# Column sums at the head of a group, and linear(3) ahead of signed(2), in a two-stage conditional residual kernel

## The chip, the cores and the metric

The kernel runs on one core of one Trainium2 chip. The metric is the device time of one execution in microseconds. A profiled execution also gives a span, from its first to its last instruction; the profile page and the trace tell of that span.

## The reference, cut to what matters

The input x is 32 samples of 32 tokens by 512 features, in float32.

```
x1  = x + (x @ W.T + b) + coeff[b] * (x @ sign[b])     sign[b] = 2*mask[b] - 1, 512 x 512 for each sample
out = x1 + weights[cond[b]].T @ x1                     a 32 x 32 matrix on the token axis of each sample
```

The masks are 32 int32 matrices of 512 by 512, 1 MB each, and nearly all of the traffic. `cond` picks one of 16 matrices for each sample. A negative index counts from the end.

## The kernel before, in words

A group is four samples (BG = 4, four times 32 tokens are 128 rows), and there are eight groups. The identity parts of both stages are folded into the weights: 1 is added on W^T's diagonal (`wT`) and on the diagonal of each 32 x 32 matrix (`cw`). The bias takes its own way. As b is the same for all tokens, its share of the output is b times one plus the column sums of the sample's 32 x 32 matrix. That column sum is a matmul of `w2_now` with a column of ones (line 363) into `gat[:, g, 0:1]`, and `finish` (line 265) adds `bias_all` times it to the second layer's product.

**Preparation.** GpSimd (from line 166 on) makes an iota `kq`, ones, an identity, `factors`, and `ones_w`, which is added to W^T. TensorE transposes W (line 296), spreads the row of conditions and coefficients over the partitions (line 301), transposes x in two halves (line 305), spreads the bias (line 324), and gathers the 32 x 32 matrices by a matmul with `onehot` (line 328). VectorE turns the conditions into indices (lines 238 to 244), makes `onehot`, `coeffs` and `wT`, and transposes the gathered matrices into `w2` (line 275) after the convert of sample 2. ScalarE moves x^T to SBUF.

**Staging.** GpSimd copies each group's part of x^T and of w2 into one of two places, `x_now` and `w2_now` (lines 195 and 198). Each copy raises `staged` by 2, so a group's x_now stands at first+2, its w2_now at first+4. The copies of group g wait for the finish of group g-2. The w2_now of group 0 waits for `w2_turned`.

**The loop.** TensorE walks the eight groups, two in each turn of a hardware loop. `linear(g, j)` is four matmuls of x_now with wT, one in each 32-column strip of the array, into `acc[:, j, :]`; each is two passes of 512 columns, so a product shows as eight matmul records. `signed(g, j)` adds the four matmuls with the sample's scaled signs and raises `acc_done`. ScalarE evacuates acc to `x1`. `second(g, j)` is the 32 x 32 product in strip j; the first three wait for three evacuations, the last for all four. VectorE converts masks to scaled signs (line 262), one sample after another, and has `finish` of group g-1 after the convert of the first sample of group g.

**Queues.** SP issues W, x and then the masks in order into eight slots. Mask b waits for `acc_done` of sample b-8. The last mask comes in three pieces, one of which ScalarE converts. The stores of groups 0 to 6 are issued after all masks, the last group's in two parts as they are finished.

The order on every engine is written out by hand; instructions of one engine run in that order.

Of the kernel before, what the change touches and what calls it, by code (L numbers as in the profile page):

```python
# [7 lines left out]
ALU = mybir.AluOpType  # L8
# [3 lines left out]
P = 128  # L12


def cond_resid_kernel(
# [38 lines left out]
    with ExitStack() as ctx:  # L54
        def sb(name, shape, dt=F32):
            return ctx.enter_context(nc.sbuf_tensor(name, shape, dt))
# [4 lines left out]
        def sem(name):  # L61
            return ctx.enter_context(nc.semaphore(name))
# [16 lines left out]
        x_now = sb("x_now", [P, 2, T, P])  # L79
        w2_now = sb("w2_now", [P, 2, BG * C])  # L80
        ident = sb("ident", [P, P])
        kq = sb("kq", [P, 1])
        ones = sb("ones", [C, P])
        row = sb("row", [1, 2 * B])
        cond_row = sb("cond_row", [1, B], I32)
        wrap = sb("wrap", [1, 2 * B])
        bias_row = sb("bias_row", [1, D])
        bias_all = sb("bias_all", [P, D])
        factors = sb("factors", [P, 2, B])
# [15 lines left out]
        cw_zero = sem("cw_zero")  # L105
        cw_landed = sem("cw_landed")
        cw_ready = sem("cw_ready")
        ident_zero = sem("ident_zero")
        ones_w_zero = sem("ones_w_zero")
        ones_w_ready = sem("ones_w_ready")  # L110
# [52 lines left out]

        @block.gpsimd
        def _(pool):
            nc.gpsimd.iota(kq[:, :], [[0, 1]], base=0, channel_multiplier=1,
                           allow_small_or_imprecise_dtypes=True)
            nc.gpsimd.memset(ones[:, :], 1.0)
            nc.gpsimd.memset(ident[:, :], 0.0).then_inc(ident_zero, 1)
            pool.wait_ge(ident_zero, 1)  # L170
            nc.gpsimd.affine_select(out=ident[:, :], in_=ident[:, :], compare_op=ALU.not_equal, fill=1.0,
                                    base=0, pattern=[[-1, P]], channel_multiplier=1)
            for n, factor in enumerate([2.0, -1.0]):
                nc.gpsimd.memset(factors[:, n, :], factor)

            nc.gpsimd.memset(ones_w, 0.0).then_inc(ones_w_zero, 1)  # L176
            pool.wait_ge(ones_w_zero, 1)
            nc.gpsimd.affine_select(out=ones_w, in_=ones_w, compare_op=ALU.not_equal, fill=1.0,  # L178
                                    base=0, pattern=[[1, T], [-1, D]], channel_multiplier=T)\
                .then_inc(ones_w_ready, 1)  # L180
            nc.gpsimd.memset(cw, 0.0).then_inc(cw_zero, 1)  # L181

            pool.wait_ge(cw_landed, 16)
            nc.gpsimd.tensor_scalar(cw[:, 0:C * C:C + 1], cw[:, 0:C * C:C + 1], 1.0, None, ALU.add)\
                .then_inc(cw_ready, 1)

            for g in range(G):
                if g == 0:
                    pool.wait_ge(xT_act, 2)
                elif g == G // 2:  # L190
                    pool.wait_ge(xT_act, 4)
                if g >= 2:

                    pool.wait_ge(y_ready, g - 1)
                nc.gpsimd.tensor_copy(x_now[:, g % 2, :, :], xT[:, :, P * g:P * g + P]).then_inc(staged, BG // 2)  # L195
                if g == 0:
                    pool.wait_ge(w2_turned, 1)
                nc.gpsimd.tensor_copy(w2_now[:, g % 2, :].rearrange("p (b d) -> p b d", b=BG),  # L198
                                      w2[:, BG * g:BG * g + BG, :]).then_inc(staged, BG // 2)
# [34 lines left out]
        @block.vector  # L234
        def _(dve):

            dve.wait_ge(small_landed, 48)
            nc.vector.tensor_scalar(wrap[:, 0:B], cond_row[:, :], 0.0, float(NCOND), ALU.is_lt, ALU.mult)\  # L238
                .then_inc(table_step, 1)
            dve.wait_ge(table_step, 1)  # L240
            nc.vector.tensor_tensor(wrap[:, B:2 * B], cond_row[:, :], wrap[:, 0:B], ALU.add)\
                .then_inc(table_step, 1)
            dve.wait_ge(table_step, 2)
            nc.vector.tensor_scalar(row[:, 0:B], wrap[:, B:2 * B], 0.0, float(NCOND - 1), ALU.max, ALU.min)\
                .then_inc(row_ready, 1)

            dve.wait_ge(bc_done, 1)
            nc.vector.tensor_scalar(onehot[:, :, :], gat[:, 1, 0:B].unsqueeze(1).to_broadcast([P, T, B]),
                                    float(GAP), kq[:, 0:1], ALU.mult, ALU.is_equal).then_inc(onehot_ready, 1)
            nc.vector.tensor_tensor(coeffs[:, :, :], gat[:, 1, B:2 * B].unsqueeze(1).to_broadcast([P, 2, B]),  # L250
                                    factors[:, :, :], ALU.mult).then_inc(coeff_ready, 1)

            for t, ready, count in [(0, wT_done, T), (2, coeff_ready, 1)]:
                dve.wait_ge(ready, count)
                nc.vector.tensor_tensor(wT[:, t:t + 2, :], acc[:, t:t + 2, :],  # L255
                                        ones_w[:, t:t + 2, :], ALU.add)\
                    .then_inc(wT_ready, 1)

            def convert(b, t0, t1):

                lo, hi = D * t0, D * t1
                return nc.vector.tensor_scalar(sgn[:, b % SLOTS, lo:hi], raw[:, b % SLOTS, lo:hi],  # L262
                                               twice_c[:, b:b + 1], minus_c[:, b:b + 1], ALU.mult, ALU.add)

            def finish(g, p0, p1):
                nc.vector.scalar_tensor_tensor(y[p0:p1, g, :], bias_all[p0:p1, :], gat[p0:p1, g % 2, 0:1],  # L266
                                               mix[p0:p1, g % 2, :], ALU.mult, ALU.add).then_inc(y_ready, 1)


            for b in range(B - 1):  # L270
                dve.wait_ge(mask_landed[b % SLOTS], 16 * (b // SLOTS) + 16)
                convert(b, 0, T).then_inc(signs, 1)
                if b == 2:
                    dve.wait_ge(gather_done, 1)
                    nc.vector.transpose(w2[:, :, :].rearrange("p b d -> p d b"),  # L275
                                        mix[:, :, :].rearrange("p n (d c) -> p (n d) c", c=C)).then_inc(w2_turned, 1)
                if b % BG == 0 and b > 0:
                    dve.wait_ge(mix_done, 2 * (b // BG))
                    finish(b // BG - 1, 0, P)
            dve.wait_ge(piece_landed[0], 16)  # L280
            convert(B - 1, 0, 2)
            dve.wait_ge(piece_landed[2], 16)
            convert(B - 1, 3, T).then_inc(signs, 1)
            dve.wait_ge(mix_done, 2 * G - 1)
            finish(LAST, 0, P - S)
            dve.wait_ge(mix_done, 2 * G)
            finish(LAST, P - S, P)

        @block.tensor
        def _(pe):  # L290
# [43 lines left out]
            def linear(g, j):  # L334
                for t in range(T):
                    nc.tensor.matmul(acc[S * t:S * t + S, j, :], x_now[:, g, t, S * j:S * j + S], wT[:, t, :],  # L336
                                     start=True, stop=False)

            def signed(g, j):
                for t in range(T):  # L340
                    last = nc.tensor.matmul(acc[S * t:S * t + S, j, :], x_now[:, g, t, S * j:S * j + S],  # L341
                                            sgn[:, BG * g + j, D * t:D * t + D], start=False, stop=True)
                last.then_inc(acc_done, 1)
# [8 lines left out]
            with nc.Fori(0, B, SLOTS, engines=bass.OrderedEngineSet([pe.engine]), hint_back_edge=True) as turn:  # L352
                for g in range(2):
                    first = BG * g

                    pe.wait_ge(staged, turn + (first + BG // 2))
                    for j in range(BG - 1):
                        linear(g, j)
                        pe.wait_ge(signs, turn + (first + j + 1))
                        signed(g, j)  # L360
                    linear(g, BG - 1)
                    pe.wait_ge(staged, turn + (first + BG))
                    nc.tensor.matmul(gat[:, g, 0:1], w2_now[0:C, g, :], ones[0:C, 0:1], start=True, stop=True)  # L363

                    pe.wait_ge(x1_ready, turn + (first + 2))
                    pe.wait_ge(signs, turn + (first + BG))
                    signed(g, BG - 1)
                    pe.wait_ge(x1_ready, turn + (first + BG - 1))
                    for j in range(BG - 1):
                        last = second(g, j)  # L370
                    last.then_inc(mix_done, 1)
                    pe.wait_ge(x1_ready, turn + (first + BG))
                    second(g, BG - 1).then_inc(mix_done, 1)
# [21 lines left out]
```

## Time and profile before

| | us |
|---|---|
| median of 3 runs | 100.4 (100.32 to 101.2) |
| the profiled execution | 101.06 |
| its span | 98.2 |
| TensorE matmul busy | 86.8 (88%) |
| VectorE busy | 55.1 (56%) |
| ScalarE busy | 25.7 (26%) |
| GpSimd busy | 24.5 (25%) |
| HBM over the span | 396 GB/s on average |

The first two lines are times of whole executions; the others are of the one profiled execution. Busy times of engines overlap, so they don't add up to the span. What lies between the profiled execution's time and its span (2.9 us) is before the first and after the last instruction.

### The profile page before, as it was taken

What the parts mean: (1) busy time and instruction counts of PE and PEld (TensorE: products, weight loads), DVE (VectorE), ACT (ScalarE), POOL (GpSimd) and SP (SyncE); (2) the same over time, 40 slices, a digit from 0 to 9 for tenths busy, and PEclk for the clock granted to TensorE, in tenths of its full rate; (3) what the DMA queues carried; (4) which work ended last, traced back from release to release, by engine and by line L of the source; (5) the groups of instructions that cost most, each with busy time, mean ns of one, the idle gap of its engine ahead of it and who ended that gap; (6) DMA issues with size and microseconds to landing.
All of it is one profiled execution on the core that took longest, in us unless ns stands there. A gap on an engine that the chain in (4) does not pass through costs nothing.

```text
span 98.2 us, 1559 instructions
## 1 busy us (share of the span) xinstructions
PE 86.8 (88%) x648; PEld 35.7 (36%) x648; DVE 55.1 (56%) x50; ACT 25.7 (26%) x39; POOL 24.5 (25%) x30
## 2 busy tenths in 40 slices
PE   0069979999999999999999999999989988998940
PEld 0068873033243424443353244243134413431200
DVE  0020976597019924981795396566557555757160
ACT  0014368013222330332132222312410331125400
POOL 6960120009108301900470074006001600000000
PEclk9999999999999999999999999999999999999999
DMA  2999999999999999999999999999999999999961
GB/s 27 400 425 427 404 424 424 420 417 424 424 417 420 420 427 424 427 420 414 427 424 424 414 417 427 427 427 420 417 420 427 420 410 424 424 413 385 408 239 53
DMA packets 6535, 38.88 MB, mean 396 GB/s; under 512 B 757, under 2 KB 757, under 8 KB 2182
## 3 DMA queue, kind: packets, MB, share of 16 engines
q1 hardware_dynamic: 6496, 38.80, 96.2%
q10 hardware_dynamic: 38, 0.07, 0.2%
q14 instruction: 1, 0.01, 0.0%
HBM read 36.77 MB, written 2.10 MB: 396 GB/s over the span
## 4 chain that ended last, share of the span: by engine, by line
PE 68%; DMA 18%; DVE 5%; POOL 5%; issue 1%; POOLq 0%
PE acc L341 23%; PE acc L336 21%; DMA raw<-in_mask_Bx4096x_ik_dram 18%; PE mix L346 10%; PE acc L296 4%; PE mix L328 4%; DVE wT L255 2%; PE acc L305 2%; POOL y L178 2%; PE gat L363 2%; POOL y L176 2%; DVE sgn L262 1%; PE gat L324 1%; DVE y L266 1%; PE gat L301 1%
## 5 line engine op out<-in xcount | busy, mean ns | idle before, releaser
L262 DVE TENSOR_SCALAR sgn<-raw,coeffs 128x2048 f32<-128x2048 int32 (+2 forms) x33 | 43.8, 1346 | 14.7 <-DMA raw<-in_mask_Bx4096x_ik_dram 14.7
L336 PE MATMUL acc<-wT,x_now 128*32 128x512 f32 x256 | 43.8, 594 | 0.0
L341 PE MATMUL acc<-sgn,x_now 128*32 128x512 f32 x256 | 40.5, 598 | 1.2 <-DVE sgn L262 1.2
L223 ACT ACTIVATE x<-acc 128x512 f32<-128x512 f32 x32 | 19.1, 597 | 55.7 <-PE acc L341 55.7
L195 POOL COPY x_now<-xT 128x512 f32<-128x512 f32 x8 | 10.8, 1347 | 39.0 <-DVE y L266 37.9
L336 PEld LDWEIGHTS acc<-wT,x_now 128*32 128x32 f32 x256 | 12.5, 109 | 16.2 <-issue 15.2
L266 DVE SCALAR_TENSOR_TENSOR y<-bias_all,gat,mix 128x512 f32<-128x512 f32 (+2 forms) x9 | 6.8, 754 | 15.8 <-PE mix L346 15.7
L346 PE MATMUL mix<-x,w_now 128*32 128x512 f32 x64 | 15.6, 595 | 0.0
L341 PEld LDWEIGHTS acc<-sgn,x_now 128*32 128x32 f32 x256 | 9.3, 108 | 14.9 <-DVE sgn L262 7.4
L198 POOL COPY w_now<-w 128x128 f32<-128x128 f32 x8 | 8.2, 1024 | 7.8 <-DVE w L275 7.8
L296 PE MATMUL acc<-ident,x 128*128 128x128 f32 x16 | 3.7, 424 | 5.7 <-POOL y L178 5.7
L346 PEld LDWEIGHTS mix<-x,w_now 128*32 128x32 f32 x64 | 3.2, 109 | 10.9 <-ACT x L223 6.2
L296 PEld LDWEIGHTS acc<-ident,x 128*128 128x128 f32 x16 | 3.3, 227 | 5.7 <-POOL y L178 5.7
L363 PEld LDWEIGHTS gat<-ones,w_now 32*128 32x128 f32 x16 | 2.3, 182 | 6.7 <-issue 6.7
L238 DVE TENSOR_SCALAR wrap<-cond_row 1x32 f32<-1x32 int32 x1 | 0.2, 169 | 6.4 <-DMA bias_row<-in_L_cond_b_dram 6.4
L328 PE MATMUL mix<-x,onehot 128*128 128x512 f32 x4 | 3.7, 1054 | 0.0
L211 ACT ACT_TABLE_LOAD x1 | 1.3, 1283 | 7.1 <-POOL x L181 7.1
L363 PE MATMUL gat<-ones,w_now 32*128 32x1 f32 x16 | 3.0, 256 | 0.0
L305 PE MATMUL acc<-ident,sgn 128*128 128x128 f32 x16 | 2.2, 289 | 0.7 <-DVE wT L255 0.7
L255 DVE TENSOR_TENSOR wT<-acc,y 128x1024 f32<-128x1024 f32 x2 | 2.3, 1216 | 0.0
L305 PEld LDWEIGHTS acc<-ident,sgn 128*128 128x128 f32 x16 | 2.0, 211 | 0.8 <-issue 0.8
L211 ACT ACTIVATE xT<-acc 128x1024 f32<-128x1024 f32 x2 | 2.0, 1025 | 0.9 <-PE acc L305 0.9
(31 smaller groups left out, 20.8 us busy)
## 6 DMA issues: line engine op xcount, KB each, us to landing
raw<-in_mask_Bx4096x_ik_dram SPq DMA_DIRECT2D x31, 1024.0 KB, 15.0
sgn<-in_x_dram SPq DMA_DIRECT2D x2, 1024.0 KB, 7.9
out_dram<-y SPq DMA_DIRECT2D x7, 256.0 KB, 15.9
x<-in_L_cond_W_dram SPq DMA_DIRECT2D x1, 1024.0 KB, 4.8
raw<-in_mask_Bx4096x_ik_dram SPq DMA_DIRECT2D x1, 512.0 KB, 16.1
raw<-in_mask_Bx4096x_ik_dram SPq DMA_DIRECT2D x2, 256.0 KB, 16.5
out_dram<-y SPq DMA_DIRECT2D x1, 192.0 KB, 2.1
x<-in_L_cond_weights_dram ACTq DMA_DIRECT2D x1, 64.0 KB, 5.3
```

Of the source, the lines that this page charges most:

```text
L195: nc.gpsimd.tensor_copy(x_now[:, g % 2, :, :], xT[:, :, P * g:P * g + P]).then_inc(staged, BG // 2)
L198: nc.gpsimd.tensor_copy(w2_now[:, g % 2, :].rearrange("p (b d) -> p b d", b=BG), w2[:, BG * g:BG * g + BG, :]).then_inc(staged, BG // 2)
L223: return nc.scalar.activation(x1[:, b % SLOTS, :], acc[:, b % BG, :], ACT.Copy)
L262: return nc.vector.tensor_scalar(sgn[:, b % SLOTS, lo:hi], raw[:, b % SLOTS, lo:hi], twice_c[:, b:b + 1], minus_c[:, b:b + 1], ALU.mult, A ...
L266: nc.vector.scalar_tensor_tensor(y[p0:p1, g, :], bias_all[p0:p1, :], gat[p0:p1, g % 2, 0:1], mix[p0:p1, g % 2, :], ALU.mult, ALU.add).then ...
L296: last = nc.tensor.transpose(acc[:, t, :].rearrange("p (a q) -> p q a", q=T)[:, q, :], w_in[:, q, :].rearrange("p (a t) -> p t a", t=T)[:, ...
L305: last = nc.tensor.transpose(bank.rearrange("p (i r) -> p r i", r=T)[:, r, :], x_in[:, n, D * r:D * r + D].rearrange("p (a t) -> p t a", t ...
L328: last = nc.tensor.matmul(mix[:, n, :], onehot[:, :, :].rearrange("n t b -> n (t b)"), cw.rearrange("n (c d) -> n d c", c=C)[:, n * NCOND: ...
L336: nc.tensor.matmul(acc[S * t:S * t + S, j, :], x_now[:, g, t, S * j:S * j + S], wT[:, t, :], start=True, stop=False)
L341: last = nc.tensor.matmul(acc[S * t:S * t + S, j, :], x_now[:, g, t, S * j:S * j + S], sgn[:, BG * g + j, D * t:D * t + D], start=False, s ...
L346: return nc.tensor.matmul(mix[S * j:S * j + S, g, :], w2_now[:, g, C * j:C * j + C], x1[:, BG * g + j, :], start=True, stop=True)
L363: nc.tensor.matmul(gat[:, g, 0:1], w2_now[0:C, g, :], ones[0:C, 0:1], start=True, stop=True)
```

## The change

The column sum's matmul moves from between linear(3) and signed(3) to the head of the group, and the one wait at the head is for x_now and w2_now both. Samples 0 and 1 keep the order linear, signed. Then come linear(2) and linear(3), then signed(2), then signed(3). VectorE's preparation of indices has one operation less, the clamp at the upper end moves into the making of `onehot`, and `kq` is now the iota divided by 8, by one more operation of GpSimd. VectorE's program has 63 instructions after this.

```diff
         @block.gpsimd
         def _(pool):
-            nc.gpsimd.iota(kq[:, :], [[0, 1]], base=0, channel_multiplier=1,
-                           allow_small_or_imprecise_dtypes=True)
+
+            nc.gpsimd.iota(lane[:, :], [[0, 1]], base=0, channel_multiplier=1,
+                           allow_small_or_imprecise_dtypes=True).then_inc(lane_ready, 1)
+            pool.wait_ge(lane_ready, 1)
+            nc.gpsimd.tensor_scalar(kq[:, :], lane[:, :], 1.0 / GAP, None, ALU.mult)
             nc.gpsimd.memset(ones[:, :], 1.0)
...
-            nc.vector.tensor_scalar(wrap[:, 0:B], cond_row[:, :], 0.0, float(NCOND), ALU.is_lt, ALU.mult)\
+            nc.vector.tensor_scalar(wrap[:, :], cond_row[:, :], 0.0, float(NCOND), ALU.is_lt, ALU.mult)\
                 .then_inc(table_step, 1)
             dve.wait_ge(table_step, 1)
-            nc.vector.tensor_tensor(wrap[:, B:2 * B], cond_row[:, :], wrap[:, 0:B], ALU.add)\
-                .then_inc(table_step, 1)
-            dve.wait_ge(table_step, 2)
-            nc.vector.tensor_scalar(row[:, 0:B], wrap[:, B:2 * B], 0.0, float(NCOND - 1), ALU.max, ALU.min)\
-                .then_inc(row_ready, 1)
+            nc.vector.scalar_tensor_tensor(row[:, 0:B], cond_row[:, :], float(-NCOND), wrap[:, :],
+                                           ALU.max, ALU.add).then_inc(row_ready, 1)
...
-                                    float(GAP), kq[:, 0:1], ALU.mult, ALU.is_equal).then_inc(onehot_ready, 1)
+                                    float(NCOND - 1), kq[:, 0:1], ALU.min, ALU.is_equal).then_inc(onehot_ready, 1)
...
                 for g in range(2):
                     first = BG * g
-
-                    pe.wait_ge(staged, turn + (first + BG // 2))
-                    for j in range(BG - 1):
+                    pe.wait_ge(staged, turn + (first + BG))
+                    nc.tensor.matmul(gat[:, g, 0:1], w2_now[0:C, g, :], ones[0:C, 0:1], start=True, stop=True)
+
+                    for j in range(2):
                         linear(g, j)
                         pe.wait_ge(signs, turn + (first + j + 1))
                         signed(g, j)
-                    linear(g, BG - 1)
-                    pe.wait_ge(staged, turn + (first + BG))
-                    nc.tensor.matmul(gat[:, g, 0:1], w2_now[0:C, g, :], ones[0:C, 0:1], start=True, stop=True)
+                    for j in range(2, BG):
+                        linear(g, j)
+                    pe.wait_ge(signs, turn + (first + BG - 1))
+                    signed(g, BG - 2)
 
                     pe.wait_ge(x1_ready, turn + (first + 2))
                     pe.wait_ge(signs, turn + (first + BG))
```

## Rows read from the trace of the kernel before

**Rows 1.** The page: engine use, and GB/s in 40 slices of the span.
```profile
PE 86.8 (88%) x648; PEld 35.7 (36%) x648; DVE 55.1 (56%) x50; ACT 25.7 (26%) x39; POOL 24.5 (25%) x30
...
GB/s 27 400 425 427 404 424 424 420 417 424 424 417 420 420 427 424 427 420 414 427 424 424 414 417 427 427 427 420 417 420 427 420 410 424 424 413 385 408 239 53
```

**Rows 2.** The chain of waits in order: start us, us, what.
```profile
5.71 3.66 PE acc L296 x16
...
16.14 3.62 PE mix L328 x4
19.76 0.99 PE acc L336 x8
20.75 0.86 PE acc L341 x8
...
70.68 17.35 DMA raw<-in_mask_Bx4096x_ik_dram
```

**Rows 3.** Windows of TensorE: stretch, us, PE busy (x), PEclk, DMA share, GB/s.
```profile
26.14:35.22 9.08, 9.08 (x76) 1.00 1.02 423
...
72.14:82.09 9.95, 9.34 (x75) 1.00 1.01 422
```

**Rows 4.** Timeline of VectorE: start us, us, line, out<-in, count, [idle before].
```profile
13.44 1.71 DVE L262 TENSOR_SCALAR sgn<-raw,coeffs 128x2048 f32<-128x2048 int32 x1 [0.67 <-DMA raw<-in_mask_Bx4096x_ik_dram]
...
19.80 1.95 DVE L275 STREAM_TRANSPOSE w<-mix 128x1024 f32<-128x1024 f32 x1
21.61 1.27 DVE L262 TENSOR_SCALAR sgn<-raw,coeffs 128x2048 f32<-128x2048 int32 x1
...
88.06 2.10 DVE L262 TENSOR_SCALAR sgn<-raw,coeffs 128x2048 f32<-128x2048 int32 x2 [1.10 <-DMA raw<-in_mask_Bx4096x_ik_dram]
90.66 0.55 DVE L262 TENSOR_SCALAR sgn<-raw,coeffs 128x512 f32<-128x512 int32 x1 [0.51 <-DMA raw<-in_mask_Bx4096x_ik_dram]
```

**Rows 5.** Timeline of TensorE and ScalarE at the loop's start and end.
```profile
19.69 0.64 PE L336 MATMUL acc<-wT,x_now 128*32 128x512 f32 x4
...
25.84 0.38 PE L363 MATMUL gat<-ones,w_now 32*128 32x1 f32 x2
26.14 1.07 PE L341 MATMUL acc<-sgn,x_now 128*32 128x512 f32 x8
...
27.27 0.60 ACT L223 ACTIVATE x<-acc 128x512 f32<-128x512 f32 x1 [1.56 <-PE acc L341]
...
87.89 1.30 PE L336 MATMUL acc<-wT,x_now 128*32 128x512 f32 x8
89.45 1.06 PE L341 MATMUL acc<-sgn,x_now 128*32 128x512 f32 x8 [0.26 <-DVE sgn L262]
...
91.62 1.06 PE L341 MATMUL acc<-sgn,x_now 128*32 128x512 f32 x8
```

**Rows 6.** Timeline of GpSimd: its head, cw, and copies of w2_now.
```profile
0.83 0.13 POOL L166 IOTA kq<- 128x1 f32 x1 [0.39 <-POOLq L385]
...
1.40 0.29 POOL L171 TENSOR_SCALAR_AFFINE_SELECT ident<-ident 128x128 f32<-128x128 f32 x1 [0.16 <-POOL ident L169]
...
11.95 0.35 POOL L184 TENSOR_SCALAR x<-x 128x32 f32<-128x32 f32 x1 [5.44 <-DMA x<-in_L_cond_weights_dram]
...
21.88 1.15 POOL L198 COPY w_now<-w 128x128 f32<-128x128 f32 x1 [7.82 <-DVE w L275]
...
77.42 0.29 POOL L198 COPY w_now<-w 128x128 f32<-128x128 f32 x1
```

**Rows 7.** The last store: its issue on SP, then its size and us to landing.
```profile
95.28 0.33 SPq L160 DMA_DIRECT2D out_dram<-y  x1
...
out_dram<-y SPq DMA_DIRECT2D x1, 64.0 KB, 2.6
```

**Rows 8.** Matmuls on acc before 16 us: duration ns min/median/max, starts, forms.
```profile
L296 PE MATMUL acc<-ident,x x16: 421/421/461, 5.7 to 9.0; 128*128 128x128 f32 x16
L305 PE MATMUL acc<-ident,sgn x16: 284/284/357, 12.9 to 14.8; 128*128 128x128 f32 x16
```

More of the change, by code:

```diff
@@ L81, in cond_resid_kernel @@
         ident = sb("ident", [P, P])
+        lane = sb("lane", [P, 1])
         kq = sb("kq", [P, 1])
@@ L85, in cond_resid_kernel @@
         cond_row = sb("cond_row", [1, B], I32)
-        wrap = sb("wrap", [1, 2 * B])
+        wrap = sb("wrap", [1, B])
         bias_row = sb("bias_row", [1, D])
@@ L107, in cond_resid_kernel @@
         cw_ready = sem("cw_ready")
+        lane_ready = sem("lane_ready")
         ident_zero = sem("ident_zero")
```

## The prediction

> **What bounds the kernel now.** I read the page first: TensorE busy in 88% of the span, and the DMA queues moving some 420 GB/s in nearly every slice [rows 1]. Two engines are close to their limit, so the averages don't say which one sets the end. The chain of waits, in order of time, does [rows 2]. It runs through GpSimd's preparations and TensorE's preamble, then through TensorE alone from the first product with W^T at 19.76 until about 70.7, then through the mask stream until 88.03, and then sample 30's signs, its product, linear(3), the column sum, the last signed product, the second layer, the last finish.
>
> Cutting the span at the start of each group's last signed product shows why it changes over [rows 3]. A group takes TensorE 9.08 us as long as it is behind (never idle); the mask stream brings four samples in 9.95 us, which is the length of the group that starts at 72.14 and the spacing of the converts: (88.06 - 13.44) / 30 = 2.487 us a sample [rows 4]. So TensorE starts late, catches up 0.87 us a group, and meets the stream in the sixth group. The reader should take from this that a late start of the loop is no loss now only as far as catching up covers it.
>
> How late? Mask 3 lands near 13.44 + 3 x 2.487 = 20.9, its signs could be there at 22.2 after a convert of 1.3 [rows 4]; TensorE takes them at 26.14 [rows 5], 3.9 us later. At the end the signs of sample 31 are ready at 90.66 + 0.55 = 91.21 [rows 4] and are taken at 91.62 [rows 5]: 0.4 us of slack, no more.
>
> **The change, part by part.**
>
> *The column sum goes to the head of the group and waits for `staged` of first+4 instead of first+2.* In groups 1 to 7 this wait costs nothing: x_now and w2_now of a group are copied nearly a group ahead (group 7's w2_now is copied at 77.42 [rows 6], ahead even of group 6's last signed product at 82.09 [rows 3]). In group 0 it is a new wait. w2_now(0) needs w2, which needs the gather's matmuls (until 19.76), then VectorE's transpose at 19.80 for 1.95 us [rows 4], then GpSimd's copy at 21.88 for 1.15 us [rows 6], so until 23.03. Now only the column sum at 25.84 waits for it, and finds it done. After the change the whole loop waits: linear, signed, every acc_done behind them. The copy won't be quicker, since convert 3 runs beside it just the same: it takes 0.29 us with VectorE still, and 1.15 beside a convert [rows 6]. From its end to the column sum's matmul 0.1 us, from that to the next pass 26.14 - 25.84 = 0.30 [rows 5]: linear(0) starts at 23.03 + 0.10 + 0.30 = 23.43 where it now starts at 19.69 [rows 5].
>
> *From there to group 0's last signed product* there are now seven products of 0.86 us (34 pieces of the chain read so, one stands in [rows 2]) and no column sum: 23.43 + 6.02 = 29.45, against 26.14. So +3.31 us, before GpSimd's part.
>
> *GpSimd's head.* An iota of 0.13 us becomes an iota, a wait and a tensor_scalar over 128x1, ahead of everything else GpSimd does. No row has that operation at that size. The hand-over is 0.16 us, as from ident's memset to its affine_select. The operation lies between 0.13 (the iota, the same 128x1) and 0.35 (tensor_scalar over 128x32) [rows 6]; I take 0.25, between them, so 0.4 us in all, with 0.25 and 0.55 as ends. It isn't hidden: GpSimd's chain to ones_w releases TensorE's first transpose at 5.71 [rows 2], and transposes, wT, x's transposes, gather and w2 follow from that in one chain. ACT's issue of the cw load, behind cw_zero, slips too, but cw is ready at 12.30 [rows 6] and used at 16.14 [rows 2]. +0.4 us: the last signed product of group 0 starts at 29.85.
>
> *linear(3) ahead of signed(2).* While TensorE is behind, nothing waits between them: the same eight products in another order, 0. acc_done comes later, and behind it stand SP's mask issues: mask 8 needs the first product, done near 25.2, and its turn in the stream comes at 13.44 + 7 x 2.487 = 30.8; mask 10 needs the third, done near 29.9, for 35.8 [rows 4]. Some 6 us of margin, so 0. The evacuation of the third sample loses its cover: before, linear(3) and the column sum lay between it and the second layer; now only signed(3). An evacuation starts 1.13 us after its product's start (27.27 beside 26.14) and lasts 0.60 [rows 5], so it ends 1.73 us on, just as TensorE comes free (2 x 0.86). But second(3), which waits for the last evacuation, isn't moved by that. I take 0, with 0.04 a group as the other end. The column sum spans all four column strips of the array and must let them run empty; it must do so now too, and that is in the 9.08. Behind second(3) it takes from the next group's first three strips the head start that they have now; the fourth strip sets the pace in both orders, 0.
>
> *VectorE's table.* One small operation and a hand-over less; TensorE reads the row only after its 16 transposes of W, which the chain shows as the later of the two [rows 2], so 0. The other constants cost 0. A shorter program by itself: the span has no wait of VectorE on its own program, 0.
>
> *Sum.* Group 7's last signed product: 29.85 + 7 x 9.08 = 93.41, against 91.62, **+1.8 us**. The signs (91.21) no longer decide: TensorE is the bound to the end. The tail behind it is the same (second layer, finish, last store 2.6 us after its issue at 95.28 [rows 7]); the stores of groups 0 to 6 run out before 95.7, as the last two slices show (239, then 53 GB/s [rows 1]), ahead of the last one. So span 100.0, and the profiled execution's 101.06 would be 102.9. That execution lies 0.66 above the median of the runs, 100.4; from the median I forecast 102.2.
>
> **The Trainium skill, weighed.** After the change TensorE is without matmuls from 20.2 to 23.5, 3.3 us, in a place where it now has no gap. The granted clock stands at 1.00 in every window [rows 3], the 2.4 GHz level. Yet the first 16 transposes, right after 5.7 us of nothing, take 421 ns each and later ones of the same form 284 [rows 8], so a slow opening is there in durations that the column doesn't show. "TensorE: Matmul & The Clock Gate", in its part on oscillation, warns that pauses between bursts of matmuls send the array back to half rate; by that rule this change would pay again after the wait. That is the second rival.
>
> **Rivals.**
> 1. *The late start is covered and only the reordering counts (not slower).* Place: group 7. If TensorE caught up before the end, as it does now, linear(3) would fill the 0.7 us in which it waits for sample 30's signs (from 87.89 + 0.86 to 89.45 [rows 5]), the column sum would be out of the tail, and the last signed product would start at 91.24, right behind its signs: -0.4 us, 100.0. It decides as soon as the loop's loss is under 93.41 - 91.21 = 2.2 us smaller than I have it, that is, if the head lost 1.5 rather than 3.7. For it: that is the tail the chain shows. Against it: seven groups of 0.87 make 6.1 us, and the lag would be 29.85 - 22.2 = 7.6.
> 2. *The clock falls in the new gap.* The slow opening lasts at least the 3.66 us of those 16 transposes [rows 2]; by 421 against 284 ns a third of such a stretch is lost, at half speed a half, 1.2 to 1.8 us, and with TensorE the bound all of it is paid: 102.2 + 1.6 = 103.8. Against it: the gap is little over half of the 5.7 us ahead of the slow opening.
> 3. *Partly covered.* The copy or the group runs faster in the new order (the copy at 0.29 us, or a group 0.05 shorter): +0.6 to +1.2, about 101.3.
> 4. *The shorter program of VectorE saves time outside the span.* 2.9 us lie there; nothing in the profile speaks for a part of it being VectorE's. With the loop's loss, at most down to 101.5.
>
> **How the numbers follow.** Forecast 0.62, rival 1 0.08, rival 2 0.18, rival 3 0.08, rival 4 0.04. A change under 1% (1.0 us) can't be told from none. The forecast's own range is 101.6 to 102.8: GpSimd's 0.25 to 0.55, 0 to 0.3 for the evacuations, and the spread of the runs. The range 101.0 to 104.2 takes in rivals 2 and 3 and leaves out rival 1. Slower by over 1% (above 101.4): forecast, rival 2, half of 3 and 4, and the noise of each, 0.82; within 1% 0.14; faster by over 1% 0.04, which no case gives but an error of mine in several.
>
> **What would show it.** The column sum's row at about 23.5, 3.3 us after the gather, with the copy of w2_now as releaser, and linear(0) behind it; the first transpose at 6.1; group windows of 9.08 throughout with no idle of TensorE; in the chain no stretch of mask stream; last signed product at 93.4. Products wider than 0.86 us after 23.8 would mean rival 2. Idle of TensorE in front of signed products in the last groups would mean rival 1; a transpose still at 5.71, that GpSimd's head costs nothing.

## The result

Four executions of the changed kernel have a median of 103.91 us (103.23 to 104.48), four of the kernel before 100.78 us. The ratio is 1.031, with an interval of 1.021 to 1.041: 3.1 us slower. The profiled execution took 103.23 us, with a span of 101.4. Before, the span was 98.2. The span is what the steps of the prediction speak of: it grew by 3.2 us. The profiled execution is the shortest of the four; the spans of the others are 101.7 to 102.7. Ratios in this document leave out executions that took over 1.5% longer than the fastest of the same kernel. What lies outside the span differs between the two profiled executions (1.8 and 2.9 us) and has a part of its own at the end of this document.

The page of the changed kernel: engine use, the granted clock in 40 slices, and GB/s.

```profile
PE 87.5 (86%) x648; PEld 29.3 (29%) x648; DVE 54.5 (54%) x49; ACT 25.7 (25%) x39; POOL 26.6 (26%) x31
...
PEclk9999999996699999999999999999999999999999
...
GB/s 45 388 427 430 404 426 420 420 426 414 423 426 420 420 426 417 420 426 423 420 430 414 420 423 426 417 430 417 420 423 426 414 430 420 394 399 405 95 53 53
```

The busy time of TensorE is nearly that of [rows 1], in a longer span. The transfers still run at some 420 GB/s, but now they fall to 95 in the third slice from the end, while TensorE is still at its products (the chain below). The clock line, all 9 before, has two digits of 6 at the loop's start. The chain of waits in order of time says the same from the other side (start us, us, what):

```profile
5.98 3.69 PE acc L298 x16
...
16.29 3.63 PE mix L330 x4
19.92 0.02 issue
19.95 1.90 DVE w L277
...
21.97 1.17 POOL w_now L203
23.14 0.04 issue
23.18 0.38 PE gat L358 x2
23.56 1.86 PE acc L338 x8
25.42 1.68 PE acc L343 x8
27.10 0.86 PE acc L338 x8
...
34.33 0.99 PE acc L338 x8
...
79.39 0.31 PE gat L358 x2
...
88.47 0.31 PE gat L358 x2
...
94.06 1.72 PE acc L343 x16
95.78 1.78 PE mix L348 x8
97.56 0.02 issue
97.58 0.77 DVE y L268
```

Three things are to be seen here. VectorE's transpose and GpSimd's copy of w2_now(0) have come into the chain, between the gather and the first column sum, where [rows 2] went straight into the products. The stretch of 17 us of mask stream has gone from the chain: TensorE sets the end all the way. And the first two products take 1.86 and 1.68 us, where the first product of a later group takes 0.99 and every other one 0.86. The column sums of two groups lie 9.08 us apart, as in [rows 3].

The windows of TensorE over these first products and the next ones (stretch, us, busy and count of the passes that run in it in whole or in part, granted clock, DMA share, GB/s):

```profile
23.49:26.90 3.41, 3.41 (x17) 0.50 1.02 423
26.90:30.36 3.46, 3.46 (x37) 1.00 1.01 419
```

For 3.41 us the granted clock is 0.50, the level of 1.2 GHz, and TensorE gets through two products in it. The same two take 0.99 and 0.86 us in a later group, so 0.87 and 0.82 us are lost: **1.7 us**, half of the stretch. The profile of before has no such stretch.

### The profile page after: what moved, and what is told of

It reads as the page before. It is cut to its first block, busy times and chain, and to the rows that moved or that the text cites. A ratio compares the mean times of both kernels' runs of the same rounds, so it can differ in the third digit from the quotient of the medians.

```text
span 101.4 us, 1559 instructions
## 1 busy us (share of the span) xinstructions
PE 87.5 (86%) x648; PEld 29.3 (29%) x648; DVE 54.5 (54%) x49; ACT 25.7 (25%) x39; POOL 26.6 (26%) x31
## 4 chain that ended last, share of the span: by engine, by line
PE 84%; POOL 6%; DVE 5%; issue 1%; POOLq 0%
PE acc L338 29%; PE acc L343 28%; PE mix L348 14%; PE acc L298 4%; PE mix L330 4%; PE gat L358 2%; DVE wT L257 2%; PE acc L307 2%; POOL y L183 2%; DVE w L277 2%; POOL y L181 2%; POOL w_now L203 1%; PE gat L326 1%; DVE y L268 1%; PE gat L303 0%
## 5 line engine op out<-in xcount | busy, mean ns | idle before, releaser
L264 DVE TENSOR_SCALAR sgn<-raw,coeffs 128x2048 f32<-128x2048 int32 (+2 forms) x33 | 43.3, 1363 | 2.8 <-DMA raw<-in_mask_Bx4096x_ik_dram 2.8
L338 PE MATMUL acc<-wT,x_now 128*32 128x512 f32 x256 | 32.9, 610 | 0.0
L343 PE MATMUL acc<-sgn,x_now 128*32 128x512 f32 x256 | 32.7, 606 | 0.0
L343 PEld LDWEIGHTS acc<-sgn,x_now 128*32 128x32 f32 x256 | 8.4, 112 | 19.9 <-issue 16.0
L203 POOL COPY w_now<-w 128x128 f32<-128x128 f32 x8 | 10.1, 1266 | 7.9 <-DVE w L277 7.9
L338 PEld LDWEIGHTS acc<-wT,x_now 128*32 128x32 f32 x256 | 7.6, 112 | 15.2 <-issue 15.1
L348 PEld LDWEIGHTS mix<-x,w_now 128*32 128x32 f32 x64 | 2.3, 108 | 11.8 <-ACT x L228 11.8
```

The costliest lines, as they stand in the source:

```text
L348: return nc.tensor.matmul(mix[S * j:S * j + S, g, :], w2_now[:, g, C * j:C * j + C], x1[:, BG * g + j, :], start=True, stop=True)
```

## The experiments

The theory to test: the 3.2 us of span are 1.5 us of late start that catching up doesn't cover, and 1.7 us of low clock that falls on products when TensorE sets the end. Rivals: the new order of products costs; GpSimd's longer head costs; the clock has to do with something other than the pause.

### One part of the change at a time

**The order alone.** Linear(3), and the column sum with its old waits, go ahead of signed(2).

```diff
-                    for j in range(BG - 1):
+                    for j in range(2):
                         linear(g, j)
                         pe.wait_ge(signs, turn + (first + j + 1))
                         signed(g, j)
-                    linear(g, BG - 1)
+                    for j in range(2, BG):
+                        linear(g, j)
                     pe.wait_ge(staged, turn + (first + BG))
                     nc.tensor.matmul(gat[:, g, 0:1], w2_now[0:C, g, :], ones[0:C, 0:1], start=True, stop=True)
+                    pe.wait_ge(signs, turn + (first + BG - 1))
+                    signed(g, BG - 2)
```

> The kernel before with the new order of products alone: linear(3) and the column sum, both with their old waits, stand ahead of signed(2). Theory (the reordering is worth only the tail, the late start is another matter): the loop still starts at 19.7; in group 7 signed(3) starts right behind its signs at 91.24 instead of 91.62, so -0.4 us, about 100.4 where before is 100.8. Rival (the order by itself costs, since the third evacuation loses its cover): 0.04 us a group, +0.3 us, 101.1.

Measured: ratio 0.998 (0.994 to 1.002), span 97.9. That is 0.3 us less span than before, where 0.4 was worked out for the tail, and too little for the interval. The rival with a cost of the order falls. The profile held a surprise, its clock (windows):

```profile
18.00:19.00 1.00, 1.00 (x3) 0.80 0.96 401
19.00:20.00 1.00, 1.00 (x5) 0.50 1.08 451
20.00:21.00 1.00, 1.00 (x8) 0.50 1.02 426
21.00:22.00 1.00, 1.00 (x8) 0.50 1.00 418
22.00:23.00 1.00, 1.00 (x12) 0.99 0.97 401
```

A low stretch lies at the loop's start here too, though TensorE was busy without a break from 14 us on, and the kernel isn't slower for it: the twelve executions have mean clocks of 0.976 to 1.000, and 97.9 to 98.1 us of span at both ends. So the pause isn't needed for the clock to fall, and a low stretch costs nothing where catching up covers it.

**The head alone.** The column sum and its wait go to the head of the group; the order and the preparation stay as before.

```diff
-                    pe.wait_ge(staged, turn + (first + BG // 2))
+                    pe.wait_ge(staged, turn + (first + BG))
+                    nc.tensor.matmul(gat[:, g, 0:1], w2_now[0:C, g, :], ones[0:C, 0:1], start=True, stop=True)
...
                     linear(g, BG - 1)
-                    pe.wait_ge(staged, turn + (first + BG))
-                    nc.tensor.matmul(gat[:, g, 0:1], w2_now[0:C, g, :], ones[0:C, 0:1], start=True, stop=True)
```

> The kernel before with the column sum and its wait at the head of the group alone; order of the products, GpSimd's and VectorE's preparation as before. Theory (one wait in group 0 makes all of it): linear(0) starts at 23.4, TensorE has been without matmuls for 3.3 us, the granted clock falls to 0.5 behind it for 3.4 us or more (1.7 us lost), last signed product at 94.6 against 91.6: +3.0 us, about 103.8. Rival (the loss is shared out over the changes of order and of the preparation): +1 to +2 us, about 102.3.

Measured: ratio 1.039 (1.032 to 1.047), span 101.8. This one part makes the whole loss. The ratio is higher than the 1.031 of the whole change because the kernel before had a median of 100.20 us in this comparison and 100.78 in the first; the spans are alike, 101.2 to 102.6 us with the head alone, 101.3 to 102.7 in the six executions of the changed kernel. In its profile the loss is more than I wrote, as the low clock lasted longer: it came in the pause, at about 21.1, and went at about 27.9. The timeline shows the pause, what ended it, and products at half pace; the last signed product starts at 95.22, not at 94.6:

```profile
23.02 0.58 PE L356 MATMUL gat<-ones,w_now 32*128 32x1 f32 x2 [3.27 <-POOL w_now L198]
23.53 1.94 PE L336 MATMUL acc<-wT,x_now 128*32 128x512 f32 x8
...
95.22 1.04 PE L341 MATMUL acc<-sgn,x_now 128*32 128x512 f32 x8
```

The windows in which the clock went down and came back:

```profile
21.00:22.00 1.00, 0.00 (x0) 0.53 1.02 426
...
27.00:28.00 1.00, 1.00 (x12) 0.56 1.05 434
```

**The preparation alone.** GpSimd's tensor_scalar and VectorE's shorter table, with the loop of before.

> The kernel before with the new preparation alone (GpSimd's tensor_scalar, VectorE's shorter table and program). Theory: the first transpose is 0.27 us later, the loop 0.15 us, and catching up covers it: 0.0 us, about 100.8. Rival 1 (the head is on the path to the end): +0.15 to +0.3 us. Rival 2 (a VectorE program of 63 instructions saves time outside the span): below -0.5 us, with the same span.

Measured: ratio 0.998 (0.994 to 1.002), span 98.1, 1.9 us outside it. No cost shows (0.2 us would be within the interval), and no saving by the 63 instructions. A low stretch (about 18.3 to 21.6) was in this profile too, without loss.

**The column sum between signed(1) and linear(2).** The rest is as in the changed kernel.

```diff
-                    pe.wait_ge(staged, turn + (first + BG))
-                    nc.tensor.matmul(gat[:, g, 0:1], w2_now[0:C, g, :], ones[0:C, 0:1], start=True, stop=True)
+                    pe.wait_ge(staged, turn + (first + BG // 2))
                     for j in range(2):
...
                         signed(g, j)
+                    pe.wait_ge(staged, turn + (first + BG))
+                    nc.tensor.matmul(gat[:, g, 0:1], w2_now[0:C, g, :], ones[0:C, 0:1], start=True, stop=True)
                     for j in range(2, BG):
```

> The changed kernel with the column sum and its wait moved from the head to between signed(1) and linear(2); the head waits for x_now alone again. Theory (only the head's wait costs): w2_now(0) is there at about 23.2, when TensorE gets to it at the earliest, so the loop starts at 19.9 and has no pause; a low clock at the loop's start, if it comes, is caught up; last signed product at 91.2: 0.3 to 0.4 us faster than before, ratio 0.997. Rival (order or preparation cost on their own): ratio 1.003 or more.

Measured: ratio 0.997 (0.993 to 1.001), span 98.0. The loss has gone with the place of one wait, and the order and the preparation of the changed kernel stand. It is the best version of this study, some 3% ahead of the changed kernel, but it isn't shown to beat the one before: its interval holds 1.

### How much late start is covered

Matmuls without use behind the gather make the loop of the kernel before start later, with no pause. They write to a bank whose contents are no longer needed:

```diff
+            nc.tensor.matmul(gat[:, 1, 0:512], onehot[:, :, :].rearrange("n t b -> n (t b)"),
+                             cw.rearrange("n (c d) -> n d c", c=C)[:, 0:16, :], start=True, stop=True)
             pe.wait_ge(xT_act, 4)
```

> The kernel before with one 512-column fill matmul behind the gather: the loop starts 1.8 us later, at 21.5, without a pause. Theory (catching up covers 2.0 us and no more: 7 x 0.87 against the lag of 3.9): the last signed product at 91.6 to 91.7, 0.0 us, ratio 1.000. Rival (any later start is paid): +1.8 us, 1.018.

Measured: ratio 1.000 (0.996 to 1.004), span 98.3.

> The same with two such matmuls: the loop starts 3.6 us later without a pause, as late as in the changed kernel, with the old order of the products. Theory: 26.14 + 3.6 + 7 x 9.08 = 93.3 against 91.6, so +1.6 us, ratio 1.016, and as the low stretch lies over the fill in most executions, not the 3.1 us of the changed kernel. Rival (the order of the changed kernel is what costs): 0 to +0.5 us.

Measured: ratio 1.015 (1.007 to 1.022), span 99.5. The starts of the loop and of the last signed product, first with one fill matmul, then with two:

```profile
21.41 1.06 PE L336 MATMUL acc<-wT,x_now 128*32 128x512 f32 x8
...
91.53 1.06 PE L341 MATMUL acc<-sgn,x_now 128*32 128x512 f32 x8
```

```profile
22.86 1.07 PE L336 MATMUL acc<-wT,x_now 128*32 128x512 f32 x8
...
92.83 1.06 PE L341 MATMUL acc<-sgn,x_now 128*32 128x512 f32 x8
```

With a start at 21.41, 1.7 us late, the last signed product is where it was in [rows 5] (0.1 us earlier); 1.45 us later at the start make it 1.30 later at the end. So of these 1.45 us 0.15 were still free: the loop may start about 21.6, 1.9 us late, at no cost. That from there on a microsecond is a microsecond is seen below, with two runs that both start later than this. The old order of products has this loss too, so it isn't the new order.

### The pause and the clock

The same fill matmuls in the changed kernel shorten the pause and leave the wait for w2_now(0) as it is.

> The changed kernel with one more 512-column matmul (1.8 us) behind the gather: the pause ahead of the first column sum is 1.5 us instead of 3.3, nothing else moves. Theory 1 (the pause brings the clock down): no stretch at 0.50 behind it, 1.7 us faster than the changed kernel, about +1.4 us against before. Theory 2 (the clock falls near the loop's start with or without a pause, as it did where the order alone and where the preparation alone was changed): a stretch at 0.50 over the first products still comes in many executions, +1.4 to +3.1 us. The median tells which is more frequent.

Measured with one of them, a pause of 1.55 us: 103.23 to 104.63 us in four executions, ratio 1.034 (1.028 to 1.040). That is the changed kernel's time. The low stretch is still behind the pause, at 0.50 from 23.6 to 27.0, over the first two products:

```profile
23.21 0.38 PE L360 MATMUL gat<-ones,w_now 32*128 32x1 f32 x2 [1.55 <-POOL w_now L203]
23.52 1.90 PE L338 MATMUL acc<-wT,x_now 128*32 128x512 f32 x8
```

My first theory of this run falls: to halve the pause doesn't keep the clock up.

> The same with matmuls of 512 and 320 columns (2.9 us): the pause is 0.4 us. Theory 1: as with half of the pause filled, +1.4 us against before in all executions. Theory 2: low stretches still come, +1.4 to +3.1 us. Besides, the 5.33 us of three 512-column matmuls left an execution 4.9 us longer than its span; if that goes with the count of matmuls in TensorE's program, this one shows a part of it, and the one with a single matmul less.

Measured with 512 and 320 columns, a pause of 0.48 us: 101.28 to 101.76 us in three executions and 103.53 in one; the ratio of the three is 1.010 (1.005 to 1.016), and the profiled one has a span of 100.0. Its profile, windows first and then the timeline:

```profile
18.00:19.00 1.00, 1.00 (x2) 0.82 1.06 442
19.00:20.00 1.00, 1.00 (x3) 0.50 0.96 401
20.00:21.00 1.00, 1.00 (x3) 0.50 1.05 434
21.00:22.00 1.00, 1.00 (x2) 0.50 0.96 401
22.00:23.00 1.00, 0.85 (x2) 0.97 1.05 434
```

```profile
19.88 1.90 PE L352 MATMUL gat<-x,onehot 128*128 128x512 f32 x2
21.60 1.25 PE L354 MATMUL gat<-x,onehot 128*128 128x320 f32 x2
23.33 0.38 PE L362 MATMUL gat<-ones,w_now 32*128 32x1 f32 x2 [0.48 <-POOL w_now L203]
23.64 1.06 PE L338 MATMUL acc<-wT,x_now 128*32 128x512 f32 x8
...
94.09 1.90 PE L348 MATMUL mix<-x,w_now 128*32 128x512 f32 x8
```

The same last row in the changed kernel:

```profile
95.64 1.90 PE L348 MATMUL mix<-x,w_now 128*32 128x512 f32 x8
```

The clock fell here as well, but over the gather and the fill, and was back before the first product. The loop starts at 23.64, even 0.15 later than in the changed kernel, its products are at full pace (the first starts 0.88 ahead of the second, the later ones 0.86 apart), and the last second layer starts at 94.09 instead of 95.64. This separates the two terms. Late start without low clock on products: 1.8 us of span (98.2 to 100.0). Low clock: 95.64 - 94.09 = 1.55, and with the 0.15 of later start 1.7 us, as the windows gave. The execution of 103.53 us has a span of 101.5 and the same mean clock as this profile, 0.983; its stretch can hardly have lain over the fill, but no profile shows where it lay.

> The changed kernel with three more 512-column matmuls behind the gather, into a bank whose contents are no longer needed: TensorE works through 2.7 us of the 3.3 us in which it waits for the copy of w2_now(0); nothing else starts earlier or later. Theory (the pause itself brings the clock down): granted clock 1.00 throughout, no passes of 0.86 us, last signed product 1.7 us earlier than in the changed kernel: about 102.2, +1.4 against before. Rival (the low clock comes from something else at the loop's start, such as the column sum with one column): clock 0.98 again and 103.9, +3.1.

Measured with three of 512 columns: clock 1.00 and products at full pace, but the fill took 5.33 us, twice what I had put down, as a matmul of this kind is two passes of 0.9 us. The column sum went from 23.18 to 24.79 and the span was 101.4. Against the run with 512 and 320 columns the loop starts 1.45 us later (25.09 and 23.64) and the last second layer 1.46 us later (95.55 and 94.09): once more one for one. The execution took 106.76 us in the median, ratio 1.063, which the span doesn't explain; the last section comes back to it.

> The kernel before, once more, for its clock and for what lies outside its span: in the profile at hand the clock was 1.00 and the execution 2.9 us longer than the span; the runs since show 1.7 to 1.9 us with clocks of 0.97 to 0.98. Theory (the low stretch at the loop's start comes in this kernel too, and catching up hides it): a clock of about 0.98, a span of 98.2 all the same. Rival: clock 1.00 again.

Measured: 101.26 us for a span of 98.3, clock 0.997, and no low stretch at the loop's start. The clock of 0.98 that I expected wasn't in this profile, but it is in others of its executions: of 51 that ran beside the experiments, seven have a mean clock of 0.974 to 0.977, and spans of 98.3 to 98.4 us like the rest. The kernel before thus has low stretches too, and they cost it nothing; where they lie in it no profile shows.

> The changed kernel once more, for the place of its low clock: half of its executions took 103.2 to 103.5 with clock 0.98, half 104.3 to 104.5 with 0.95. Theory (the longer ones have a longer or a second low stretch over products): a profile of the longer kind shows more than 3.4 us at 0.50 behind 23.2; one of the shorter kind shows the stretch from 23.5 to 26.9 again.

Measured: 105.42 us in its profiled execution, 103.14 in the other; 1.4 us of the difference is in the spans, 102.7 and 101.3, and 0.9 outside them. Windows of the longer one:

```profile
18.80:23.30 4.50, 1.25 (x2) 0.50 1.03 428
23.80:28.60 4.80, 4.80 (x25) 0.50 1.02 427
28.90:32.00 3.10, 3.10 (x36) 1.00 1.01 420
```

The clock fell at about 18.5, during the gather, stayed down through the pause and for the 4.8 us of products of the second window. That costs 2.4 us where the first profile lost 1.7, and the loop started at 23.83 instead of 23.49: 1.0 of the 1.3 us by which this span, 102.7, is longer than the 101.4 of the first profile. How long the low clock lasts over products thus makes most of the difference within the span between these two. All six executions of the changed kernel agree: those with a mean clock of 0.983 have spans of 101.3 to 101.7 us, those with 0.950 of 102.6 and 102.7.

In all, four profiles with a pause of 1.5 us or more ahead of the loop (the changed kernel twice, the head alone, the half-filled pause) had the low clock on products. In ten with a shorter pause or none (both of the kernel before among them), two had it on the first products, one over the gather and the fill alone, seven not at all before 90 us. The spans of all executions bear this out. In the sixteen with a pause of 1.5 us or more the span is 101.2 to 102.7 us. Three kernels start the loop about as late with a pause of 0.5 us at most (the old order with two fill matmuls, the changed kernel with 512 and 320 columns, and the last run of this document); of their twelve executions eleven have a span of 99.5 to 100.2 us, one of 101.5.

So a low clock on the products went with the pause every time. That the pause is what makes the clock fall isn't shown. In two of the four profiles it fell just behind the pause (23.5 and 23.6), with the head alone within the pause (21.1), in the repeat before it, in the gather. What makes it fall in the runs without a pause isn't settled either.

## Why the prediction was right or wrong

It gave 102.2 us, 101.0 to 104.2, with 0.82 for slower; 103.9 is in the range and on the side forecast. But the likeliest case wasn't the one that came, and its own range, 101.6 to 102.8, doesn't hold 103.9; the outer range does, for the sake of rival 2. Rival 2 is the case that came, at 103.8, with a chance of 0.18. By the steps:

- *The bound now and the catching up* (0.87 us a group, a lag of 3.9, the stream met in the sixth group): right. The late starts with fill showed the cover directly, 1.9 us free and then one for one. The sum has the same: 3.71 us of later start make 1.79 at the end.
- *The head's wait in group 0*: right in its links and sizes. The copy of w2_now(0) took 1.17 us, the pause was 3.27, and the releaser is the one named. Alone it makes the kernel as slow as the whole change does.
- *GpSimd's head*, 0.4 us: too large. The tensor_scalar over 128x1 took 0.23, and the next memset came 0.3 later, so the first transpose moved by 0.27. The gather moved by 0.15 only (16.07 to 16.22), as the matmul of the row took 0.55 instead of 0.69; this matmul took 0.43 to 0.69 in the profiles, of either kernel, and where the preparation alone was changed it took 0.69 and the gather moved by 0.29. Linear(0) started at 23.49, not 23.83. That it started at 23.83 in the repeat is a coincidence: there 0.2 us of it come from the column sum at half clock (0.51 instead of 0.31 to linear(0)).
- *The order of products, the evacuations, the mask issues, VectorE's table* at 0: right. Groups of 9.08 us, 0.998 for the order alone, 0.998 for the preparation alone, neither to be told from 1.
- *The tail*: the same as before, as forecast.
- *The clock*: **the step that failed.** The sum held 0 for it and only rival 2 had a price. The argument against rival 2, that the gap is little over half of the 5.7 us ahead of the slow opening, was a comparison with a single instance, and no evidence that a shorter gap leaves the clock alone. The pause of 1.55 us had a low stretch behind it too. Rival 2's price, 1.2 to 1.8 us from the transposes' 421 against 284 ns, held in the first profile, 1.7; the 2.4 of the repeat is beyond it.

So the forecast's +1.8 against +3.1 measured: the mechanism of the late start was right, and its size is what the run with the filled pause shows: a span of 100.0, as in the sum, if partly by luck, as that loop started 0.2 us earlier than in the sum and the tail was 0.2 longer (two more of its executions have spans of 99.5 and 99.6). The rest is the low clock on the products. "TensorE: Matmul & The Clock Gate" of the Trainium skill, in its part on HAM oscillation, warns of pauses between bursts, and in this case the trace of the changed kernel agrees (0.50 over 3.41 us behind 3.27 us of pause); in its repeat the clock had fallen before the pause began. The runs add that a fall of the clock costs nothing while TensorE still catches up.

## What to carry to other kernels

When an engine starts late and catches up, measure the cover before a wait is put ahead of its loop: when its last product starts now, less when it would start if the engine never waited. Here that is 91.62 - (26.14 + 7 x 9.08) = 1.9 us, as the runs with fill showed, and the loop's start slipped by 3.8. A pause of TensorE ahead of products on the bounding path should be counted twice, once as time and once as a stretch of products at half clock; here the second share was 1.7 us or more in each profile with a pause of 1.5 us or more. A small operation that needs a late operand belongs where that operand is ready anyway: between the first two samples and the last two this column sum was free.

## What the runs showed of the hardware that was not expected

**A low stretch without a pause.** With TensorE busy in every window from 14 us on, the clock went to 0.50 at about 18.6 (order alone) and 18.3 (preparation alone). Both times TensorE was in the gather.

**The gather's pace doesn't follow the clock.** Its four passes of 512 columns took 3.68 or 3.69 us both at 1.00 throughout and where 0.50 began within them, some 0.9 a pass. The fill matmul of 512 columns, which reads the same way, took 1.72 us to the start of the next matmul both at 0.50 (512 and 320 columns) and at 1.00 (two fill matmuls in the old order). In the repeat of the changed kernel, by line and form, beside the bias matmul, which reads contiguous columns:

```profile
L330 PE MATMUL mix<-x,onehot 128*128 128x512 f32 x4 | 3.7, 1054 | 0.0
L326 PE MATMUL gat<-bias_row,ones 1*128 1x512 f32 x2 | 1.1, 640 | 0.0
```

The moving operand of the gather is read with a stride of 32 elements, 128 bytes. The Trainium skill's page "SBUF — State Buffer" ("Door 1: The DMA port swizzle", its note on cachelines) says that reads which go to a new 16-byte line each time are penalised, with four fp32 elements as the free stride. The 0.9 against 0.53 us a pass (two passes of the bias matmul lie between 15.17 and 16.22 in the changed kernel) agrees with that; the two matmuls differ in their rows too (128 and 1), and no run here changed the stride alone.

**Time outside the span.** It was 1.7 to 1.9 us in most profiled executions, 2.3 in one, 2.7 to 3.0 in others, among them both of the kernel before (101.06 for 98.2, 101.26 for 98.3), and 4.9 with the three fill matmuls. What makes the levels up to 3.0 differ is open. The last run went after the 4.9 us, with a third fill matmul that is small:

> The changed kernel with fill matmuls of 512, 320 and 32 columns behind the gather: as the one with 512 and 320, plus a third matmul that is next to nothing in time. Theory (what lies outside the span grows with the third matmul in TensorE's program, whatever it takes): span about 100.0, execution 4.9 us longer, about +4.5 us against before. Rival (the 4.9 us came from the loop's later start in that kernel): 1.8 us outside, +1.4 us against before.

Measured: 104.86 us for a span of 99.9, 5.0 outside. Three of its four executions took 104.7 to 105.3, one 102.06, so they don't form one level and no ratio is given. With one or two fill matmuls it was 1.7 to 1.8. The third adds about 3 us in seven of eight executions, whether it takes 1.8 us itself or next to nothing. So the later start of the loop isn't the cause; that it is the number of instructions in TensorE's program is argued and not shown.
